# LRPE linear attention with a gated mix: 32-column key-value tiles, a re-laid first unit, mean times rstd on ScalarE, a re-ordered drain

### Which function is being tuned?

```python
def attn(x, Wqkvu, bqkvu, Wout, bout, theta, ln_w, ln_b):      # H = 16 heads of DH = 16
    q, k, v, u = jnp.split(x @ Wqkvu.T + bqkvu, 4, axis=-1)
    q, k, v = tohead(q), tohead(k), tohead(v)
    q, k = lrpe(silu(q), theta, n), lrpe(silu(k), theta, n)     # concat [t*cos(theta*i), t*sin(theta*i)]
    out = einsum('bhmn,bhne->bhme', einsum('bhmd,bhnd->bhmn', q, k), v)   # no mask, no softmax
    out = layernorm(out.reshape(b, n, d)) * ln_w + ln_b
    return (u * out) @ Wout.T + bout

def ffn(x, W_r, W_k, W_v, mu_r, mu_k):
    x_prev = shift_by_one_token(x)
    xr, xk = mu_r * x + (1 - mu_r) * x_prev, mu_k * x + (1 - mu_k) * x_prev
    return sigmoid(xr @ W_r.T) * (square(relu(xk @ W_k.T)) @ W_v.T)

return x + attn(xn, ...) + ffn(xn, ...)
```

### Which lines change?

`G`, the column width of a key-value tile, goes from 64 to 32, so `gather_kv` writes 4 blocks of 32 rows in place of 2 of 64, from twice as many matmuls with 33 moving columns in place of 65. Unit 0: the high part is taken from PSUM directly and not from the copy `xn_t`; the product of k and v begins with its high-high terms before the low parts are there; unit 1 has a buffer of its own and is loaded at the start; constants and bias rows are loaded in other pieces and another order; the angle tables take one step less on VectorE, are turned before the sine and not after it, and ScalarE takes the sine out of PSUM. In units 1 to 3, x of the next unit is turned behind the first u product. The product of the negated mean and rstd of the attention norm, and of unit 0's norm, moves from GpSimd to ScalarE as one-column activations. The drain has a new order on three engines, other PSUM banks and buffers, and the last output product is done in two halves of 256 columns, each with its own finish and store. `mix_o` waits for each channel half of its input by itself. Other parts of the diff (loop bodies, buffer choices, the drain's order on ScalarE and VectorE) are cut below.

```diff
-G = 64
+G = 32
+BLOCKS = P // G
...
+        x_second = k_act[:].rearrange("p c n -> p (c n)").rearrange("p (t d) -> p t d", t=T)
+
+        def x_of(u):
+            return x_second if u == 1 else x_in
...
-            sp.dma_start(w_raw[:, 0], w_qkvu[0]).then_inc(w_loaded[0], 16)
-            sp.dma_start(w_raw[:, 1], w_qkvu[1]).then_inc(w_loaded[1], 16)
+            sp.dma_start(w_raw[:, 0], w_qkvu[0]).then_inc(wkv_loaded, 16)
+            sp.dma_start(rows[:], bias_rows).then_inc(rows_loaded, 16)
+            sp.dma_start(const[:, C_THETA:C_END], consts[:, C_THETA:C_END]).then_inc(theta_loaded, 16)
+            sp.dma_start(w_raw[:, 1], w_qkvu[1]).then_inc(wqu_loaded, 16)
+            sp.dma_start(x_second, x_tm[1].rearrange("p (t d) -> p t d", t=T)).then_inc(x_loaded, 16)
...
-                pool.wait_ge(rstd_ready, part)
-                nc.gpsimd.tensor_tensor(nmr[:, at], nmr[:, at], rstd[:, at], ALU.mult).then_inc(nmr_ready, 1)
+                if u > 0:
+                    pool.wait_ge(rstd_ready, part)
+                    nc.gpsimd.tensor_tensor(nmr[:, at], nmr[:, at], rstd[:, at], ALU.mult).then_inc(nmr_ready, 1)
...
-                pool.wait_ge(rstd2_ready, 2 * c + h + 1)
-                nc.gpsimd.tensor_tensor(nmr2[:, at], nmr2[:, at], rstd2[:, at], ALU.mult).then_inc(nmr2_ready, 1)
...
+            def norm_first(h):
+                tiles = (2 * h, 2 * h + 1)
+                act.wait_ge(rstd_ready, h + 1)
+                for t in tiles:
+                    ins = nc.scalar.activation(nmr[:, t:t + 1], nmr[:, t:t + 1], ACT.Copy, scale=rstd[:, t:t + 1])
+                ins.then_inc(nmr_ready, 1)
+                act.wait_ge(nmr_ready, h + 1)
                 for t in tiles:
                     nc.scalar.activation(x_in[:, t], x_in[:, t], ACT.Identity, bias=nmr[:, t:t + 1], scale=rstd[:, t:t + 1]
                                          ).then_inc(xn_ready, 1)
...
-                act.wait_ge(xn_t_ready, part)
+                act.wait_ge(xn_turned if u < 2 else xn_t_ready, part)
                 wait(act, u_proj, 2 * u)
-                nc.scalar.activation(xn_hi[:, :, at], xn_t[:, u % 2, :, 1 + at.start:1 + at.stop], ACT.Copy
-                                     ).then_inc(xn_hi_ready, 1)
+                nc.scalar.activation(xn_hi[:, :, at], turned(u, at) if u < 2 else xn_t[:, u % 2, :, 1 + at.start:1 + at.stop],
+                                     ACT.Copy).then_inc(xn_hi_ready, 1)
...
-                act.wait_ge(nmr2_ready, 2 * c + h + 1)
+                n = 2 * c + h + 1
+                at = slice(2 * h, 2 * h + 2)
+                act.wait_ge(mv2_ready, 2 * n)
+                nc.scalar.activation(nmr2[:, at], mv2[:, at, 0], ACT.Copy, scale=-1.0).then_inc(neg2_ready, 1)
+                act.wait_ge(neg2_ready, n)
+                act.wait_ge(rstd2_ready, n)
+                for t in (2 * h, 2 * h + 1):
+                    ins = nc.scalar.activation(nmr2[:, t:t + 1], nmr2[:, t:t + 1], ACT.Copy, scale=rstd2[:, t:t + 1])
+                ins.then_inc(nmr2_ready, 1)
+                act.wait_ge(nmr2_ready, n)
...
+            def turned_rot(i, j):
+                act.wait_ge(rot_turned, 2 * i + j + 1)
+                (sine, cosine)[i](rot_t[:, j, 1 - i], rot_ps[i][j][:]).then_inc(rot_t_ready, 1)
...
+            norm_first(0)
+            high_xn(0, 1, first)
+            norm_first(1)
...
+                for t in range(T):
+                    ins = nc.vector.tensor_scalar(a[:, t], theta_bc, pos[:, t:t + 1], INV_TWO_PI, ALU.mult, ALU.mult)
+                ins.then_inc(angle_step, 1)
                 dve.wait_ge(angle_step, 1)
-                nc.vector.tensor_scalar(k, a, INV_TWO_PI, ROUND, ALU.mult, ALU.add).then_inc(angle_step, 1)
-                dve.wait_ge(angle_step, 2)
-                nc.vector.tensor_scalar(k, k, -ROUND, None, ALU.add).then_inc(angle_step, 1)
+                nc.vector.tensor_scalar(k, a, ROUND, -ROUND, ALU.add, ALU.add).then_inc(angle_step, 1)
 
             def angle_remainder():
                 a, k = angle[:, 0], angle[:, 1]
+                dve.wait_ge(angle_step, 2)
+                nc.vector.tensor_tensor(a, a, k, ALU.subtract).then_inc(angle_step, 1)
...
+            def finish_last(i, at):
+                c = U - 1
+                dve.wait_ge(w_done, 2 * c + 2 + i)
+                dve.wait_ge(y_part, U + 1)
+                nc.vector.scalar_tensor_tensor(y[:, c % Y_SLOTS, 1, at], last_ps[i][:, at], bout[:, 1:2], y[:, c % Y_SLOTS, 1, at],
+                                               ALU.add, ALU.add).then_inc(y_ready, 1)
...
-            low_xn(0, 1, first)
-            dve.wait_ge(consts_loaded, 16)
-            angle_product()
+            angle_turns()
             low_xn(0, 2, second)
-            angle_turns()
             angle_remainder()
             dve.wait_ge(wqu_hi_ready, 1)
             nc.vector.tensor_tensor(w_lo[:, :, 2 * D:4 * D], w_raw[:, 1], w_hi[:, :, 2 * D:4 * D].bitcast(F32), ALU.subtract
                                     ).then_inc(w_lo_ready, 1)
+            angle_size()
...
+            def proj_kv(t, first):
+                for xp, wp in TERMS:
+                    if first and (xp, wp) == (0, 1):
+                        pe.wait_ge(w_lo_ready, 1)
+                    if first and (xp, wp) == (1, 0):
+                        pe.wait_ge(xn_lo_ready, 1)
+                    for c in range(C):
...
-                            for h in range(2):
+                            for h in range(BLOCKS):
                                 d0 = c * P + h * G
                                 ins = nc.tensor.matmul(kv_out[h * G:(h + 1) * G, 2 * c + s, 0:G + 1], k_rot[:, t, s, d0:d0 + G],
-                                                       v_sb[:, t, 2 * c + h, 0:G + 1], start=t == 0 and c == 0 and s == 0,
+                                                       v_sb[:, t, BLOCKS * c + h, 0:G + 1], start=t == 0 and c == 0 and s == 0,
...
-            keep_warm(7)
-            turn_xn(0, (0, 1))
-            keep_warm(4)
-            turn_xn(0, (2, 3))
+            turn_first(0)
+            keep_warm(1)
             pe.wait_ge(wkv_hi_ready, 1)
-            pe.wait_ge(w_lo_ready, 1)
-            pe.wait_ge(sel_ready, 1)
-            pe.wait_ge(bk_ready, 1)
             project_kv(0)
...
+            gather_kv(0)
             pe.wait_ge(xn_t_ready, 2)
-            turn_xn(1, range(T))
-            gather_kv(0)
-            pe.wait_ge(xn_t_ready, 3)
-            turn_rot(0)
+            turn_xn(1)
+            pe.wait_ge(angle_step, ANGLE_STEPS)
+            pe.wait_ge(q_ready, 2)
+            pe.wait_ge(u_ready, 1)
+            turn_angle(0)
+            pe.wait_ge(u_ready, 2)
+            pe.wait_ge(kv_read, 4)
+            turn_angle(1)
...
-            mix_o(C5, 1)
             turn_z(C6)
             pe.wait_ge(z_ready, T * C6)
             attend(C7, 0)
             pe.wait_ge(z_ready, T * C6 + 2)
             attend(C7, 1)
+            pe.wait_ge(tanh_ready, 2 * F7 + 1)
+            mix_o(C5, 1)
+            pe.wait_ge(tanh_ready, 2 * F7 + 2)
+            mix_v(F7, 0)
+            pe.wait_ge(y_ready, 2 * C5 + 1)
+            mix_v(F7, 1)
+            turn_z(C7)
             pe.wait_ge(y_ready, 2 * C5 + 2)
-            mix_v(F7, 0)
-            pe.wait_ge(tanh_ready, 2 * F7 + 2)
             mix_o(C6, 0)
-            pe.wait_ge(y_ready, 2 * C5 + 1)
+            pe.wait_ge(rv_ready, 2 * F7 + 1)
             mix_o(C6, 1)
-            turn_z(C7)
+            pe.wait_ge(rv_ready, 2 * F7 + 2)
+            mix_o(C7, 0)
             pe.wait_ge(y_ready, 2 * C6 + 1)
-            mix_v(F7, 1)
-            pe.wait_ge(y_ready, 2 * C6 + 2)
-            mix_o(C7, 0)
-            pe.wait_ge(rv_ready, 2 * F7 + 1)
-            mix_o(C7, 1)
+            mix_o(C7, 1, last_ps[0], first)
+            pe.wait_ge(z_ready, T * U)
+            mix_o(C7, 1, last_ps[1], second)
```

More of the change, by code:

```diff
@@ L120, in lrpe_block_kernel @@
         o_ring = tok_ps[0], tok_ps[1], kv_ps
+        last_ps = ch_ps[1], tok_ps[0]
         def pair(i):
@@ L224, in store_y @@
                 sp.dma_start(out[c], y[:, c % Y_SLOTS]).then_inc(stored[c % Y_SLOTS], 16)
-            load_x(1)
-            for s in range(U):
+            load_x(2)
+            for s in range(1, U):
                 f = f_of(s)
@@ L240, in _ @@
             last = U - 1
-            for j in range(C):
-                sp.wait_ge(y_ready, 2 * last + 1 + j)
-                sp.dma_start(out[last][:, j], y[:, last % Y_SLOTS, j]).then_inc(stored[last % Y_SLOTS], 16)
+            sp.wait_ge(y_ready, 2 * last + 1)
+            sp.dma_start(out[last][:, 0], y[:, last % Y_SLOTS, 0]).then_inc(stored[last % Y_SLOTS], 16)
+            for i, at in enumerate((first, second)):
+                sp.wait_ge(y_ready, 2 * last + 2 + i)
+                sp.dma_start(out[last][:, 1, at], y[:, last % Y_SLOTS, 1, at]).then_inc(stored[last % Y_SLOTS], 16)
             for i in range(Y_SLOTS):
                 n = len(range(i, U, Y_SLOTS))
```

(197 more changed lines are left out.)

177 lines of the change are left out of this document (99 added, 78 removed).

### Where does the old version spend its time?

One profiled execution on the slowest core, in us unless ns is written; L12 is line 12 of the kernel. 1 busy time (PEld: TensorE's weight loads), 2 busy tenths in 40 slices (PEclk: granted clock), 3 DMA queues, 4 the chain that ended last, 5 costly groups with the idle time before them and its releaser, 6 DMA issues.

```text
span 274.2 us, 5004 instructions
## 1 busy us (share of the span) xinstructions
PE 255.2 (93%) x1734; PEld 212.3 (77%) x1734; DVE 218.2 (80%) x480; ACT 192.0 (70%) x347; POOL 41.5 (15%) x66
## 2 busy tenths in 40 slices
PE   2899989999999999999999999999999988979975
PEld 2778767887887888988898878988898777867953
DVE  3696889885896879878878698778778789978873
ACT  2678789659838955898298936898269943877550
POOL 2301310030010001300313020400012004323200
PEclk9999999999999999999999999999999999999997
DMA  7510404001200400020032002100120004010212
GB/s 241 224 68 19 138 1 155 0 0 62 96 0 0 157 1 0 2 76 2 38 115 80 1 2 81 74 2 0 72 84 1 2 0 137 19 76 1 79 76 77
DMA packets 4489, 15.50 MB, mean 57 GB/s; under 512 B 497, under 2 KB 625, under 8 KB 4337
## 3 DMA queue, kind: packets, MB, share of 16 engines
q1 hardware_dynamic: 4176, 14.68, 14.9%
q10 hardware_dynamic: 288, 0.50, 0.7%
HBM read 10.99 MB, written 4.19 MB: 55 GB/s over the span
## 4 chain that ended last, share of the span: by engine, by line
PE 65%; ACT 15%; DVE 9%; issue 6%; POOL 2%; DMA 1%; ACTq 0%; POOLq 0%
PE ch_ps L937 23%; PE tok_ps L921 14%; PE ch_ps L930 9%; PE tok_ps L984 8%; PE kv_ps L970 4%; ACT x_in L306 3%; PE turn_ps L909 2%; ACT z_th L393 2%; PE turn_ps L995 2%; DMA x_in<-x_tm 1%; ACT q_aff L400 1%; POOL nmr L270 1%; DVE xn_lo L744 1%; DVE kv_acc L665 1%; PE tok_ps L924 1%
## 5 line engine op out<-in xcount | busy, mean ns | idle before, releaser
L327 ACT ACTIVATE k_sb<-tok_ps 128x256 f32<-128x256 f32 x32 | 12.3, 385 | 35.3 <-PE tok_ps L924 35.3
L268 POOL TENSOR_TENSOR rstd<-ve,neg_half 128x2 f32<-128x2 f32 x16 | 17.9, 1116 | 95.7 <-DVE nmr L592 95.7
L260 POOL TENSOR_TENSOR rstd<-ve,neg_half 128x4 f32<-128x4 f32 (+1 forms) x9 | 9.5, 1058 | 121.1 <-DVE nmr L576 121.1
L930 PE MATMUL ch_ps<-xn_hi,w_hi 128*128 128x512 f32 x64 | 26.2, 409 | 0.6 <-DVE w_lo L771 0.6
L921 PE MATMUL tok_ps<-w_hi,xn_hi 128*128 128x512 f32 x64 | 25.6, 400 | 0.7 <-issue 0.7
L930 PE MATMUL ch_ps<-xn_hi,w_lo 128*128 128x512 f32 x64 | 25.3, 395 | 0.0
L930 PE MATMUL ch_ps<-xn_lo,w_hi 128*128 128x512 f32 x64 | 25.3, 395 | 0.0
L921 PE MATMUL tok_ps<-w_lo,xn_hi 128*128 128x512 f32 x64 | 25.2, 394 | 0.0
L921 PE MATMUL tok_ps<-w_hi,xn_lo 128*128 128x512 f32 x64 | 25.2, 393 | 0.0
L641 DVE TENSOR_TENSOR k_rot<-k_sb,rot 128x512 f32<-128x512 f32 x32 | 21.6, 687 | 3.9 <-ACT k_sb L327 3.9
L393 ACT ACTIVATE z_th<-tok_ps,nmr,rstd 128x256 f32<-128x256 f32 x28 | 14.3, 567 | 13.9 <-POOL nmr L270 13.9
(11 more groups left out here) (130 smaller groups left out, 683.5 us busy)
## 6 DMA issues: line engine op xcount, KB each, us to landing
y<-x_cm SPq DMA_DIRECT2D x8, 512.0 KB, 4.2
x_in<-x_tm SPq DMA_DIRECT2D x7, 512.0 KB, 3.4
out<-y SPq DMA_DIRECT2D x7, 512.0 KB, 2.6
q_rot<-w_qkvu SPq DMA_DIRECT2D x2, 512.0 KB, 6.0
q_rot<-w_mix SPq DMA_DIRECT2D x1, 1024.0 KB, 8.5
x_in<-x_tm SPq DMA_DIRECT2D x2, 256.0 KB, 4.2
out<-y SPq DMA_DIRECT2D x2, 256.0 KB, 2.0
rows<-bias_rows ACTq DMA_DIRECT2D x1, 256.0 KB, 4.9
```

The costliest lines, as they stand in the source:

```text
L268: nc.gpsimd.tensor_tensor(rstd2[:, at], ve2[:, at], neg_half[:, at], ALU.pow).then_inc(rstd2_ready, 1)
L327: nc.scalar.activation(k_sb[:, t], tok_ps[t % 2][:, 0:D], ACT.Silu).then_inc(k_ready, 1)
L930: ins = nc.tensor.matmul(ps[:], w_parts[wp][:, c, w0:w0 + P], x_parts[xp][:, c], start=c == 0 and (xp, wp) == (0, 0), stop=c == C - 1 and ...
```

### How fast was the old version?

| what | value |
|---|---|
| time, median of 3 (lowest to highest) | 276.11 us (275.85 to 276.5) |
| time of the profiled execution | 275.98 us |
| its span in the trace | 274.2 us |
| TensorE matmul busy | 255.2 us, 93% |
| VectorE busy | 218.2 us, 80% |
| ScalarE busy | 192.0 us, 70% |
| GpSimd busy | 41.5 us, 15% |
| TensorE busy from 0 to 10 us, 10 to 20 us | 5.07 us, 8.66 us |
| TensorE busy from 100 to 125 us | 25.00 us |
| TensorE busy from 225 to 245 us, 265 us to the end | 17.29 us, 4.58 us |
| granted TensorE clock, mean | 0.993 |

### Faster or slower?

New time over old: 1.027, so slower.

| | before | after |
|---|---|---|
| median, us | 275.98 (4 runs) | 283.34 (4 runs, 282.17 to 284.12) |
| ratio, 95% interval | | 1.027 (1.022 to 1.033) |
| span of the profiled execution | 274.2 | 281.6 |
| TensorE, VectorE, ScalarE busy | 255.2, 218.2, 192.0 | 262.5, 213.5, 202.7 |
| granted TensorE clock, mean | 0.993 | 0.991 |

A forecast was written before the change was run, and what follows sets the result against it. The prediction took TensorE to bound the middle of the kernel, and chains through ScalarE, VectorE and GpSimd the start and drain. Sum: 276.1 - 4 - 1.5 - 2 - 0.5 = about 268 us; stated 268.7 us, range 264 to 274 us.

The forecast's parts named there:

- ScalarE's small extra activations cost nothing at 70% busy: ScalarE, whole kernel: the added small activations were thought to cost no time, so they got no term in the sum.
- The gather: Gather of each unit: 128 records of 33 columns take 1.6 us, not 2.09, so 4 us less in sum.
- full overlap: Gather: four 32-column tiles fully side by side would take half, some 1.05 us, 8.3 us less over eight units.
- in full: Middle of the kernel: TensorE, busy from 100 to 125 us, sets the time, so all it is spared counts.
- The rival by which 128 records would keep 33 ns each: Gather: 4.2 us each, 16.7 us more in all, 289 us; strongest way to slower (chance of slower 0.11).
- Start: Unit 0: without the xn_t copy and an angle step, q product 2 us earlier, of which 1.5 us kept.
- Drain: End of the kernel: 2 us from GpSimd's products and new order, 0.5 us from halves and a smaller last store.
- the step I named: Drain: GpSimd's products of 0.76 and 2.50 us in the chain become short activations; with the new order 2 us.

### Why was the prediction wrong?

I forecast 268.7 us, faster; it was 283.3 us, slower. Point by point:

1. **The main cause was not in the sum.** The change cuts the two tiles of the bias product of k (`sel` and `bk_pair`) from 128 to 64 partitions, beside moving their load. I read that as a smaller load and gave it no term. It makes TensorE go from 128-row to 64-row products and back in every one of 32 token tiles. A token tile of the k/v projection went from 1.51 to 1.91 us, with the weight load idle 0.37 us ahead of each 64-row load (11.7 us in all). With the bias tiles alone put back on 128 partitions the changed kernel took 272.7 us, 0.9% faster than before; with them alone cut to 64, the kernel before took 286.0 us, 11.4 us more. A second 64-row product in a row added only 0.12 us per tile (289.9 us), so it is the change that costs. Without this cause the time, 272.7 us, would have lain in my range of 264 to 274 us, near its upper end. That it is a wait for running products to end is my reading: it fits the late weight loads on both sides. The Trainium skill, TensorEngine Tiling (Array Packing), Key Properties, says that changing the tiling mode drains the TensorE. The traces agree as far as they go, and put the price at 0.40 us for there and back. Going from 128-column products into the gather and out again has the same signs in both kernels: its weight load is idle for up to 0.4 us first, and the steps are 0.09 us longer on the way in and 0.12 and 0.10 us on the way out, about 0.3 us. That was paid once per unit before and after; the 64-row products are entered four times per unit. In the k/v projection TensorE shows as busy throughout, so a share of busy time would never have shown it.

2. **"ScalarE's small extra activations cost nothing at 70% busy" failed.** The change moved the product of the attention norm's negated mean and rstd from GpSimd to ScalarE. The 70% is an average over the whole span. In units 4 to 6 the chain after the projections is q_aff, z_th, xr_hi, z_th, xn_t, u_sb, xn_hi on ScalarE, one behind the other; three one- or two-column activations take 0.74 us per half of a unit there. Moved alone into the kernel before, they made it 4.1 us slower (278.9 us). Moved back to GpSimd in the changed kernel with 128-row bias tiles, they took it from 272.7 to 265.5 us, 7.2 us less. The profiled executions of the two are 8.9 us apart: 4.5 us in units 4 to 6, 1.6 us in the drain, and 2.8 us ahead of unit 2, where they were granted different clocks, so that part is not shown to be theirs; some 6.1 us are.

3. **The gather: right mechanism, size off by what binds.** I put it at 1.6 us, between full overlap (1.05) and none; it measured 1.30 us in place of 2.09, so 6.3 us less TensorE work, more than the 4 I took. Alone, the narrower tiles gave 3.6 us (271.0 us). Units 2 and 3 gave the 0.8 us in full, units 4 to 6 only 0.5, 0.2 and 0.6 us, and the drain nothing; in units 5 and 7 of the kernel before the chain runs through ScalarE and VectorE and the gather is not in it, and why unit 4 gave less than the full 0.8 us was not traced. That the sum of 3.6 us came close to my 4 is luck: I had called TensorE's saving time "in full" from one busy stretch, 100 to 125 us, and the gather's new time was too high. The rival by which 128 records would keep 33 ns each was wrong: they come every 10 ns.

4. **Start.** The projection did begin 2.5 us earlier (9.65 against 12.16 us), but unit 1 did not: 29.7 against 29.5 us, since the four slower token tiles (1.6 us) and a granted clock of 0.83 between 10 and 20 us stand in between. With 128-row bias tiles and the attention norm's product on GpSimd, at a granted clock of 1.00, the q product starts at 16.9 us in place of 19.0, the 2 us that I had read off, and unit 1 starts at 27.4 us, 2.1 us earlier; unit 1 itself then takes 26.7 us against 25.5 in the kernel before with 32-column tiles, which gives 1.3 us of it back. So the start is worth 0.8 us, where I had taken 1.5; the sign was right.

5. **Drain: the step I named failed, and other parts of the new order gained more.** I took 2.5 us, chiefly for GpSimd's products of 0.76 and 2.50 us leaving the chain. Moved alone to ScalarE, these products made the old drain 0.9 us longer (the last 12 products start 72.2 us after the start of unit 7 against 71.3), and the new one 1.6 us longer. The profiled drain went from 79.2 to 75.6 us, but 1.5 us of that is a low clock in the execution before (12 products in 4.59 us against 3.05 at full clock), so the change made it about 2 us shorter, with slower bias tiles and ScalarE's activations in it. That this lies near my 2.5 us is luck. With both harms taken out it is 72.4 us against 77.6 us in the kernel before with 32-column tiles: 5.2 us by the new order, the buffers and the halves, with the product on GpSimd. Which part of the new drain brings the 5.2 us was not tried.

The separate measurements nearly add up. From the kernel before at 274.6 us, the tiles alone give 3.6 us less; start, drain order and the rest of the change 5.5 us less (271.0 to 265.5 us); ScalarE's product alone 4.1 us more; the 64-row bias tiles alone 11.4 us more. That makes 281.0 us, and 283.3 were measured. The 2.3 us that are left fit ScalarE's product costing more in the changed kernel (7.2 us) than in the old one, where in units 4 and 6 TensorE still covered 0.6 us of its price; the clock ahead of unit 2 is in the 7.2 us too.

### What carries over to other kernels?

Look at the row count of every product before and after a change, the tiny ones too: a 64-row product among 128-row ones costs more than the rows it saves (0.40 us per pair of changes), and the 64 zero rows that avoid it cost nothing here (1.51 and 1.52 us per token tile with them). Before giving work to an engine because its share is low, look at the chain of waits in each stage for stretches where its instructions stand back to back; there even a one-column instruction is paid in full. A saving on TensorE counts only in the units where TensorE ends the unit's chain. And before two stretches of two executions are compared, look at the granted clock in each: here 1.5 us of the drain's apparent gain were the clock.

### What was not expected of the hardware?

- A 128-to-64-row change and back: 0.40 us per pair at the full granted clock, seen as a late weight load (0.37 us idle) and as longer steps on both sides; a further 64-row product costs 0.12 us. Entering and leaving the column tiles of the gather costs about 0.3 us with the same signs.
- Four 32-column tiles side by side: 128 records of 33 columns in 1.30 us, one each 10 ns, against 33 ns for 65 columns in two 64-column tiles. The Trainium skill, TensorEngine Tiling (Array Packing), Instruction Overhead, states an overhead of about 60 cycles for each matmul; at 2.4 GHz that is an estimate of 25 ns, and the records here come closer together than that. As the latency of one product, which the section also speaks of, it is not contradicted: these records go to four tiles in turn.
- A one-column Copy with a per-partition scale takes 288 ns on ScalarE, a two-column one with a constant scale 198 ns (means of 32 and of 16 in the kernel after).
